# Second LayerNorm output made by one VectorE operation a tile instead of a VectorE shift and a ScalarE scale-and-shift

**Trace summary.** How to read it: one execution, slowest core, us unless ns; L and a number is a source line. 1 busy time by engine, 2 the same in 40 slices (tenths; PEclk the granted TensorE clock), 3 DMA queues, 4 the chain that set the end, 5 groups by cost and what they waited for, 6 DMA issues and landing times. The chain is left out here.

```text
span 2705.9 us, 58289 instructions
## 1 busy us (share of the span) xinstructions
PE 2569.5 (95%) x16355; PEld 2267.3 (84%) x16355; DVE 2200.6 (81%) x4679; ACT 1871.1 (69%) x3632; POOL 1912.4 (71%) x1652
## 2 busy tenths in 40 slices
PE   4888859999999999999999999999999799999999
PEld 3666648888888888888888888888887599999999
DVE  3666659999999999999999999999997466666665
ACT  1455558888888888889888988898887133333332
POOL 2887849999999999999999999999999000000000
PEclk9999989999999999999999999999999699999999
DMA  6994233344344434443443344344432499999996
GB/s 227 342 350 154 85 120 144 146 155 155 143 152 155 151 144 147 155 152 143 155 155 145 144 153 155 145 149 155 154 139 93 187 366 374 377 365 375 373 372 257
DMA packets 152837, 541.61 MB, mean 200 GB/s; under 512 B 18579, under 2 KB 20544, under 8 KB 152788
## 3 DMA queue, kind: packets, MB, share of 16 engines
q1 hardware_dynamic: 140576, 514.70, 50.5%
q0 software_dynamic: 9408, 24.25, 2.9%
q10 hardware_dynamic: 2804, 2.07, 0.3%
HBM read 272.84 MB, written 269.57 MB: 200 GB/s over the span
## 5 line engine op out<-in xcount | busy, mean ns | idle before, releaser
L872 POOL TENSOR_TENSOR wL<-w,wH 128x1024 fp32r<-128x1024 f32 x196 | 471.7, 2407 | 2.8 <-ACT wH L1010 2.7
L1307 ACT ACTIVATE wTH<-wTg 128x2048 fp32r<-128x2048 f32 x98 | 187.8, 1918 | 379.1 <-PE banks L1229 379.1
L1227 PE MATMUL banks<-ML,wTH 128*128 128x256 f32 x1568 | 439.8, 280 | 7.9 <-DVE wTL L1284 7.9
L1228 PE MATMUL banks<-MH,wTL 128*128 128x256 f32 x1568 | 439.5, 280 | 0.0
L1229 PE MATMUL banks<-MH,wTH 128*128 128x256 f32 x1568 | 439.5, 280 | 0.0
L887 POOL TENSOR_TENSOR w<-e,erec 128x1024 f32<-128x1024 f32 x196 | 374.9, 1913 | 0.4 <-DVE erec L967 0.4
L1060 PE MATMUL banks<-CL,yTH 128*128 128x512 f32 x784 | 325.1, 415 | 4.1 <-DVE yTL L972 4.0
L1078 PE MATMUL banks<-wL,yH 128*128 128x512 f32 (+1 forms) x784 | 327.6, 418 | 1.4 <-POOL wL L872 1.4
L1284 DVE TENSOR_TENSOR wTL<-wTg,wTH 128x2048 fp32r<-128x2048 f32 x98 | 224.5, 2292 | 121.6 <-ACT wTH L1307 121.6
L1080 PE MATMUL banks<-wH,yL 128*128 128x512 f32 (+1 forms) x784 | 313.1, 399 | 0.0
L1082 PE MATMUL banks<-wH,yH 128*128 128x512 f32 (+1 forms) x784 | 310.7, 396 | 0.0
(11 more groups left out here) (201 smaller groups left out, 7223.7 us busy)
## 6 DMA issues: line engine op xcount, KB each, us to landing
wT_s<-wT SPq DMA_DIRECT2D x196, 512.0 KB, 3.3
wTg<-wT_s SPq DMA_DIRECT2D x98, 1024.0 KB, 7.2
nbr<-fill SPq DMA_DIRECT2D x98, 512.0 KB
ns<-nbr SPq DMA_DIRECT2D x98, 512.0 KB, 4.9
x_s<-x SPq DMA_DIRECT2D x98, 512.0 KB, 2.7
x1g<-x_s SPq DMA_DIRECT2D x98, 512.0 KB, 8.8
xs<-in_x SPq DMA_DIRECT2D x97, 512.0 KB, 4.0
out_x<-res SPq DMA_DIRECT2D x97, 512.0 KB, 5.7
```

The lines of the kernel that those rows point to most:

```text
L872: pool.tensor_tensor(wL[:, r2, :], w[:, r2, :], wH[:, r2, :].bitcast(F32), ALU.subtract).then_inc(wL_ready, 1)
L1227: pe.matmul(to, wTH[:, r, at], ML[:, k, :], start=(k == 0), stop=False)
L1228: pe.matmul(to, wTL[:, r, at], MH[:, k, :], start=False, stop=False)
```

**Starting point.**

| | before |
|---|---|
| median of 3 runs | 2708.41 us |
| the profiled execution, time / span | 2707.89 us / 2705.9 us |
| granted TensorE clock, mean of the span | 0.986 |
| PE / DVE / ACT / POOL busy, whole span | 95% / 81% / 69% / 71% |
| PE / DVE / ACT / POOL busy in 1200 to 1300 us | 100.00 / 95.40 / 89.79 / 97.32 us |
| start of the shift operation in two steps that follow one another | 1204.99 and 1213.74 us |
| y on ScalarE (line 1003), 128x256, mean of one in 1000 to 1500 us | 593 ns |

**Computes.**

```python
def _layernorm(x, eps=1e-05):
    m = jnp.mean(x, axis=-1, keepdims=True)
    v = jnp.var(x, axis=-1, keepdims=True)
    return (x - m) / jnp.sqrt(v + eps)

# graph layer: h = [layernorm(x), mean of layernorm(x) over incoming edges]
out = relu(h @ W + b)
x1 = x + out / max(norm(out), 1e-12)
# slice attention over all nodes
y = layernorm(x1)
fx_mid, x_mid = y @ W_fx + b_fx, y @ W_x + b_x                # 8 heads of 64
w = softmax((x_mid @ W_slice + b_slice) / temp)               # 64 slices a head
slice_token = (w^T @ fx_mid) / (sum(w) + 1e-5)
out_slice = attention over the 64 slice tokens of each head
result = x1 + (w @ out_slice) @ W_out + b_out
```

**Patch.** The shift operation on VectorE (minus mean times root, 128x2) and ScalarE's two scale-and-shift activations of a pair go. In the place of the shift VectorE makes `y` of the two tiles with one `tensor_scalar` each: subtract the mean, multiply by the root, both operands read per partition. The waits that guarded the write of `y` move from ScalarE to VectorE, and the wait that guards `mv` counts `y_ready` instead of `shift2_ready`.

```diff
@@ VectorE, in the step, after the first LayerNorm's bn_aggr
                     n, r2, r4, gslot, t0 = at_pair(turn, j, 5)
                     if inside(n, PAIRS):
-                        at_least(v, y_ready, n - 1)
+                        at_least(v, y_turned, n - 1)
+                        at_least(v, yL_ready, n - 1)
                         v.wait_ge(pow_ready, n + 5)
-                        v.scalar_tensor_tensor(shift2[:, r2, :], mv[:, (j - 5) % 2, 1, :, 0], -1.0,
-                                               roots[:, r4, 2:4], ALU.mult, ALU.mult).then_inc(shift2_ready, 1)
+                        gate(v)
+                        for t in range(2):
+                            last = v.tensor_scalar(y[:, r2, t, 0:D], x1[:, gslot, t0 + t, :], mv[:, r2, 1, t, 0:1],
+                                                   roots[:, r4, 2 + t:3 + t], ALU.subtract, ALU.mult)
+                        last.then_inc(y_ready, 1)
@@ VectorE, before the second LayerNorm's bn_aggr
-                        at_least(v, shift2_ready, n - 1)
+                        at_least(v, y_ready, n - 1)
@@ ScalarE, in the step, after yH
-                    n, r2, r4, gslot, t0 = at_pair(turn, j, 5)
-                    if inside(n, PAIRS):
-                        at_least(act, y_turned, n - 1)
-                        at_least(act, yL_ready, n - 1)
-                        act.wait_ge(shift2_ready, n + 1)
-                        for t in range(2):
-                            last = act.activation(y[:, r2, t, 0:D], x1[:, gslot, t0 + t, :], ACT.Identity,
-                                                  bias=shift2[:, r2, t:t + 1], scale=roots[:, r4, 2 + t:3 + t])
-                        last.then_inc(y_ready, 1)
```

More of the change, by code:

```diff
@@ L728, in build @@
             x1 = sb("x1", [P, 4, TILES, D], stack=stage)
-            shift2 = sb("shift2", [P, 2, 2], stack=stage)
             y = sb("y", [P, 2, 2, D + 1], stack=stage)
@@ L764, in build @@
             x1_ready = sem("x1_ready")
-            shift2_ready = sem("shift2_ready")
             y_ready = sem("y_ready")
```

**After the run.** The edit cost 10.2% of the run time.

| | before | after |
|---|---|---|
| median | 2710.43 us (4 runs) | 2986.46 us (4 runs) |
| ratio | | 1.1016, 95% interval 1.0994 to 1.1038 |
| the profiled execution, time / span | 2707.89 / 2705.9 us | 2989.61 / 2987.7 us |
| granted TensorE clock | 0.986 | 0.988 |

The change costs 276.03 us. The granted clock is the same to 0.002, so the loss is not there. The table of stretches says where to look: the changed kernel in three stretches of 100 us of the second stage, with the busy time of each engine.

What follows compares the result with a forecast made beforehand. The prediction took VectorE waiting beside GpSimd to bound the second stage: 1.4 + 6.8 + 0.13 + 1.9 + 0.13 us, about 10.35 us a step against 8.75, over 196 steps 310 us more, so 3018 us, range 2720 to 3080.

Steps and rivals of the forecast that it cites:

- ScalarE is not what bounds the stage: Second stage: ScalarE gives up 2 x 0.593 us a step, but VectorE beside GpSimd is what counts.
- The shift stands waiting for GpSimd, and tensor_scalar will need the same thing: VectorE, second stage: the 1.05 us shift mostly waits for GpSimd's x1; tensor_scalar needs what GpSimd holds for about 0.13 us.
- Before the second is ready, GpSimd's w has started: Second y on VectorE: it ends only behind GpSimd's w (1.91 us), at about 1208.2 instead of 1206.04.
- The case in which both pass ahead of w: GpSimd lets both y operations through before w: some 0.3 us a step, 2765 us.
- A loop of 10.35 us, 310 us in all: Second-stage step through y, aggregate, x1 and w: 10.35 us against 8.75, 1.6 us x 196 = 310 us, so 3018 us.
- The two don't contend, 2706 us: Strongest opposing case: both y operations take 0.75 us together in place of 1.05, PE stays the bound, 2706 us.

**Why the prediction was right.**

**The main cause.** The change replaced one operation of VectorE that waits for GpSimd by two, and GpSimd's w, its operation of 128x1024 that follows x1, slips in between. (x1, w and y are the outputs of the operations meant: GpSimd makes x1 and then w, VectorE y.) The first y waits for the end of x1, as the old shift did; before the second can go, GpSimd has begun w (1.95 us), and the second ends 0.15 us after w. The two take 2.48 us where they take 0.74 us beside an idle GpSimd. The second LayerNorm's aggregate stands behind them on VectorE, GpSimd's first operation of the step waits for that aggregate, and so GpSimd idles 1.50 us a step; the step goes from 8.75 to 10.19 us. With both tiles made by one operation (with the first tile's mean and root for both), so that there is one wait, the kernel took 2748.93 us instead of 2986.46. With the two operations left as they are but moved behind the aggregate, it took 2718.39 us.

**"ScalarE is not what bounds the stage": right.** Taking 2 x 0.593 us a step from it gave nothing. Its busy share fell from 89.79 to 68.52 of 100 us while the kernel got 276 us slower, and to 77.56 in the variant of 2718.39 us, whose step is as long as before.

**"The shift stands waiting for GpSimd, and tensor_scalar will need the same thing": right.** It was read from two ends that coincide (the shift's at 1206.04 with x1's at 1206.03) and from one row of the same operation in the first stage, which ended 0.12 us behind a GpSimd operation. That row was no accident: of the 80 such operations between 103 and 337 us of the kernel before, 35 last more than 0.43 us, and each of them ends 0.10 to 0.13 us behind a GpSimd operation that was running when it began. In the changed kernel the ends are 0.16 and 0.15 us behind x1 and w. With the form of the operation that also writes out its sum, and without the root, none waited: the 110 between 1000 and 1500 us lasted 0.473 to 0.483 us beside a busy GpSimd, and the kernel took 2761.19 us. No run tells the form from the missing root. The Trainium skill, SBUF — State Buffer, section "Who interferes with whom", has this rule: GpSimd's ports are VectorE's second pair, an instruction of VectorE that uses two ports takes it exclusively for its whole length, and `tensor_scalar` can be such an instruction, except in the form that also writes out its accumulator. The traces here agree on both forms: 1.99 us, ending 0.15 us behind w, in the one, and 0.48 us beside x1 and w in the other. The 512 elements in one operation ended 0.29 us after x1 and the 256 ended 0.16 us after it: 256 more elements cost 0.13 us, near 2 elements a nanosecond, an estimate from these two rows.

**"Before the second is ready, GpSimd's w has started": right, and the step on which the size hung.** The case in which both pass ahead of w was given 2765 us and did not come in the full pipeline.

**"A loop of 10.35 us, 310 us in all": right mechanism, 34 us too much.** Measured it is 10.19 us, and 1.44 x 196 = 282 us beside 276 measured. Term by term (L843 is GpSimd's first operation of a step, which needs the aggregate; x1 and w are its last two):

| term | predicted, us | measured, us |
|---|---|---|
| end of y to GpSimd's L843 | 1.4 | 1.35 (1211.63 to 1212.98) |
| L843 to the end of the next x1 | 6.8 | 6.78 (1202.79 to 1209.57) |
| end of x1 to the end of w | 0.13 + 1.9 | 1.91 (1209.57 to 1211.48) |
| end of w to the end of the second y | 0.13 | 0.15 (1211.48 to 1211.63) |

The mis-sized term is the third, by 0.12 of the 0.17 us by which the terms, 10.36 in sum, exceed the measured 10.19. It let w start only when the first y had ended and then added w's whole duration, which gave 2.03 us. In the kernel before w already ended 1.86 us after x1 (1206.03 to 1207.89), as its row begins 0.05 us before x1 ends, and the change made that 1.91: the first y puts w's end off by 0.05 us and not by 0.13. The first term was 0.05 us too long.

**"The two don't contend, 2706 us": did not come,** but one variant came near that time. With y moved behind the aggregate, so that it starts late in w and GpSimd's next operation no longer waits behind it, the kernel took 2718.39 us, 1.0024 of before (1.0011 to 1.0037). Even then nothing was won: PE was already at 100 of 100 us in the stage before, and VectorE's room has no one waiting for it.

**What stays open.** In that last variant a shorter wait (the pair takes 1.01 us instead of 2.48) and an aggregate that no longer stands behind it came together, and no run separates their shares.

**What to carry to other kernels.**

Before work moves to VectorE beside a GpSimd that runs without gaps, ask for each operation whether it needs GpSimd's ports, and count the operations, not the elements: each may have to wait out a GpSimd operation, so two short ones in a row can cost the next GpSimd operation in full (2.48 us for the pair here), while one of double length has one wait (1.21 us). An odd duration in the kernel before (here 1.05 us for two elements a partition, ending with the neighbour's operation) is the sign to look for. Then put such operations behind whatever the other engine is waiting for, not in front of it.

**What the runs showed of the hardware that was not expected.**

- The wait is not symmetric. The second y, 256 elements, lasted 1.99 us beside GpSimd's w, but w went only from 1.91 to 1.95 us with the two operations in the kernel, and to 2.10 us with one operation of 512 elements in their place.
- A form that is slower alone can make the faster kernel: 2 x 0.48 us with the output's sum (and without the root), never waiting, gave 2761.19 us, against 2986.46 us with the form that does a pair in 0.74 us when it meets nothing.
- In the kernel that also writes the sums, VectorE's loop of eight steps has two accumulator reads a step more, and VectorE stood 1.36 + 1.52 us once in a pass with no releaser in the profile. The same kernel moved 35 packets of instructions between 1000 and 1500 us, where the kernels without the reads moved none and did not stand. So the longer loop most likely waits for its instructions to be loaded; no run tested it.
